# One buffer slot per head group for the attention rows, and row loads of 48 partitions

## The edit

`SLOTS` is 8, so that no row load waits for a slot. The three maximum rows move behind the 48 data rows and the three mask rows; the row loads carry the 48 data rows alone, and the constant rows are no longer stored to DRAM by SyncE: GpSimd stores the mask parts once and loads them straight into `kr`, and a fill and memsets give the rest, in two halves. The weight loads wait for the rows of group 2 (before: group 1), the clears for the rows of the last group. `high_at` has other places. In the scores the row slices end behind the rows in use.

```diff
-MAX_ROW = 0
-DATA_ROW = 3
-MASK_ROW = DATA_ROW + ROWS
-SLOTS = 4
+MASK_ROW = ROWS
+MAX_ROW = MASK_ROW + 3
+USED = MAX_ROW + 3
+SLOTS = B * NG
...
-        high_at = [6 + (11 * n) // 2 for n in range(in_units)]
+        high_at = [6 + 7 * n if n < 8 else 60 + 4 * (n - 8) for n in range(in_units)]
         low_at = [v + 3 for v in high_at]
...
-            def store_consts():
-
-                for m in range(3):
-                    sp.dma_start(k_rows_d[:, ROWS + m].rearrange("b h t -> b h t"),
-                                 mpart[:, m:m + 1, :].broadcast_to([B, H, IMG + S])).then_inc(masked, 16)
-                for b in range(B):
-                    sp.dma_start(q_rows_d[b, 0:DATA_ROW],
-                                 zero_row[:, :].rearrange("p (o t) -> p o t", o=1).broadcast_to([3, H, S])
-                                 ).then_inc(masked, 16)
...
-                if n >= SLOTS:
-                    sp.wait_ge(s_done, s_index(n - SLOTS + 1, 0))
                 for i in range(2):
                     heads = slice(g * G + i, (g + 1) * G, 2)
-                    q_to = slice(HALF * i, HALF * i + DATA_ROW + ROWS)
-                    k_to = slice(HALF * i + DATA_ROW, HALF * i + DATA_ROW + ROWS + 3)
-                    sp.dma_start(qr[q_to, n % SLOTS], q_rows_d[b, :, heads, :]).then_inc(qk_in[n % SLOTS], 16)
-                    sp.dma_start(kr[k_to, n % SLOTS], k_rows_d[b, :, heads, :]).then_inc(qk_in[n % SLOTS], 16)
+                    to = slice(HALF * i, HALF * i + ROWS)
+                    sp.dma_start(qr[to, n], q_rows_d[b, :, heads, :]).then_inc(qk_in[n], 16)
+                    sp.dma_start(kr[to, n], k_rows_d[b, :, heads, :]).then_inc(qk_in[n], 16)
...
             store_parts(0)
-            sp.wait_ge(mask_ready, 1)
-            store_consts()
             sp.wait_ge(filled, 2)
             sp.wait_ge(trimmed, 1)
-            sp.wait_ge(masked, 16 * (3 + B))
             rows_stored(0)
             load_rows(0)
             load_rows(1)
...
             rows_stored(1)
-            for n in range(groups):
+            sp.wait_ge(trimmed, 2)
+            for n in range(NG, groups):
+                load_rows(n)
+                store_max(n - NG)
+            for n in range(groups - NG, groups):
                 store_max(n)
-                if 0 < n and n + SLOTS - 1 < groups:
-                    load_rows(n + SLOTS - 1)
...
+            def place_mask(b):
+
+                for i in range(2):
+                    rows = slice(HALF * i + MASK_ROW, HALF * i + MASK_ROW + 3)
+                    pool.dma_start(kr[rows, b * NG:(b + 1) * NG, :, IMG:].rearrange("p s j t -> p (s j) t"),
+                                   mask_d[b].rearrange("m (o t) -> m o t", o=1).broadcast_to([3, NG * PAIRS, S])
+                                   ).then_inc(masked[b], 16)
...
-            pool.wait_ge(qk_in[1], 64)
+            pool.wait_ge(qk_in[2], 64)
             for n in range(W_RING):
                 load_weights(n)
+            pool.wait_ge(qk_in[groups - 1], 64)
             x0_clear = x0_d.rearrange("(h p n w) c -> h p n (w c)", h=2, p=P, w=CLEAR_RUN)
...
+            fill_slots(qr, 1, 1)
+            fill_slots(kr, 2, 1)
...
-                pe.wait_ge(qk_in[n % SLOTS], 64 * (n // SLOTS + 1))
+                pe.wait_ge(qk_in[n], 64)
+                pe.wait_ge(masked[b], 32)
```

More of the change, by code:

```diff
@@ L121, in sem @@
             return ctx.enter_context(nc.semaphore(name))
-        q_rows_d = dram("q_rows", (B, DATA_ROW + ROWS, H, S), BF16)
-        k_rows_d = dram("k_rows", (B, ROWS + 3, H, IMG + S), BF16)
+        q_rows_d = dram("q_rows", (B, ROWS, H, S), BF16)
+        k_rows_d = dram("k_rows", (B, ROWS, H, IMG + S), BF16)
+        mask_d = dram("mask_parts", (B, 3, S), BF16)
         FREE1 = 1 + 2 * B * S
@@ L150, in build @@
             mres = sb("mres", [B, S], F32, pre)
+            rows_sb = sb("rows_sb", [P, D], F32, pre)
+            mpart = sb("mpart", [B, 3, S], BF16, pre)
             vb_bc = sb("vb_bc", [P, D], F32, pre)
@@ L219, in build @@
             pimg = sb("pimg", [P, 2, S], F32, at)
-            mpart = sb("mpart", [B, 3, IMG + S], BF16, at)
-            zero_row = sb("zero_row", [3, S], BF16, at)
             fill = sb("fill", [P, 3], F32, at)
@@ L227, in build @@
             kr = sb("kr", [P, SLOTS, PAIRS, IMG + S], BF16, at)
-            rows_sb = sb("rows_sb", [P, D], F32, at)
             proj_sb = sb("proj_sb", [P, D], F32, at)
@@ L305, in build @@
         rows_out = [sem(f"rows_out{n}") for n in range(2 * B)]
-        fill_ready, filled, trimmed, masked, wqk_ready, own_ready = sems(
-            "fill_ready filled trimmed masked wqk_ready own_ready")
+        masked = [sem(f"masked{b}") for b in range(B)]
+        fill_ready, filled, trimmed, mask_stored, wqk_ready, own_ready = sems(
+            "fill_ready filled trimmed mask_stored wqk_ready own_ready")
         a_done, a_used, m_parts, s_done, exp_done, pv_done, o_ready, cnt_ready, slot_ready, tab_ready = sems(
@@ L503, in store_parts @@
                     n = 2 * b + i
-                    rows = k_rows_d[b, 0:ROWS] if i else q_rows_d[b, DATA_ROW:DATA_ROW + ROWS]
+                    rows = k_rows_d[b] if i else q_rows_d[b]
                     rows = rows.rearrange("(c d) h t -> (d h) c t", d=HD)
@@ L550, in store_max @@
                     to = HALF * i + MAX_ROW
-                    sp.dma_start(qr[to:to + 3, n % SLOTS], mrow[i:3 * G:2, n % 2, :]
-                                 ).then_inc(max_in[n % SLOTS], 16)
+                    sp.dma_start(qr[to:to + 3, n], mrow[i:3 * G:2, n % 2, :]).then_inc(max_in[n], 16)
             store_parts(0)
-            sp.wait_ge(mask_ready, 1)
-            store_consts()
             sp.wait_ge(filled, 2)
             sp.wait_ge(trimmed, 1)
-            sp.wait_ge(masked, 16 * (3 + B))
             rows_stored(0)
@@ L632, in _ @@
             for i in range(2):
-                pool.memset(fill[HALF * i + MAX_ROW:HALF * i + MAX_ROW + 3, 2:3], ONES2)
-                last = pool.memset(fill[HALF * i + 32:HALF * i + MASK_ROW + 3, 1:2], ONES2)
+                pool.memset(fill[HALF * i + 32:HALF * i + MASK_ROW + 3, 1:2], ONES2)
+                last = pool.memset(fill[HALF * i + 32:HALF * i + MAX_ROW + 3, 2:3], ONES2)
             step(last)
             for i in range(2):
-                last = pool.memset(fill[HALF * i + 32:HALF * i + MASK_ROW, 1:2], 0.0)
+                pool.memset(fill[HALF * i + 32:HALF * i + MASK_ROW, 1:2], 0.0)
+                last = pool.memset(fill[HALF * i + 32:HALF * i + MAX_ROW, 2:3], 0.0)
             last.then_inc(fill_ready, 1)
@@ L647, in _ @@
                 pool.memset(t[:, :, :], 0.0)
-            pool.memset(mpart[:, :, 0:IMG], 0.0)
-            pool.memset(zero_row[:, :], 0.0)
             step(pool.memset(early[:, 0:3], 0.0))
@@ L699, in _, with trim @@
             pool.wait_ge(mask_in, 16)
[L700 to L704, removed]
-            pool.wait_ge(filled, 2)
-            pool.memset(kr[MAX_ROW:MAX_ROW + 3, :, :, 1:IMG], 0.0)
-            pool.memset(kr[HALF + MAX_ROW:HALF + MAX_ROW + 3, :, :, 0:32], 0.0)
-            pool.memset(kr[HALF + MAX_ROW:HALF + MAX_ROW + 3, :, :, 33:IMG], 0.0).then_inc(trimmed, 1)
+            step(pool.tensor_copy(mpart[:, 0, :], mask_sb[:, :]))
+            step(pool.tensor_tensor(mres[:, :], mask_sb[:, :], mpart[:, 0, :], ALU.subtract))
+            step(pool.tensor_copy(mpart[:, 1, :], mres[:, :]))
+            pool.tensor_tensor(mpart[:, 2, :], mres[:, :], mpart[:, 1, :], ALU.subtract).then_inc(mask_ready, 1)
+            def place_mask(b):
[4 more added lines that the diff above has]
+                                   ).then_inc(masked[b], 16)
+            def trim(b):
+                mine = slice(b * NG, (b + 1) * NG)
+                pool.memset(kr[32:HALF, mine, :, 1:IMG], 0.0)
+                pool.memset(kr[HALF + 32:P, mine, :, 0:32], 0.0)
+                pool.memset(kr[HALF + 32:P, mine, :, 33:IMG], 0.0).then_inc(trimmed, 1)
+            pool.wait_ge(mask_ready, 1)
+            pool.dma_start(mask_d.rearrange("b m t -> b m t"), mpart[:, :, :]).then_inc(mask_stored, 16)
+            pool.wait_ge(filled, 2)
+            trim(0)
+            pool.wait_ge(mask_stored, 16)
+            place_mask(0)
+            pool.wait_ge(filled, 4)
+            trim(1)
+            place_mask(1)
             def load_weights(n):
@@ L796, in _, with fill_slots @@
             act.dma_start(uv_sb, uv_w).then_inc(uk_in, 16)
+            def fill_slots(t, col, b):
+                flat = t[:, b * NG:(b + 1) * NG].rearrange("p s j t -> p (s j t)").bitcast(F32)
+                act.activation(flat, fill[:, 0:1].broadcast_to([P, flat.shape[1]]), ACT.Identity,
+                               bias=fill[:, col:col + 1]).then_inc(filled, 1)
             act.wait_ge(fill_ready, 1)
             for t, col in ((qr, 1), (kr, 2)):
-                flat = t[:, :, :, :].rearrange("p s j t -> p (s j t)").bitcast(F32)
```

(21 more changed lines are left out.)

## What the kernel has to compute

```python
k = concatenate([k_img, k_word], axis=1); v = concatenate([v_img, v_word], axis=1)
scores = einsum('bhqd,bhkd->bhqk', q, k) / sqrt(8)
scores = where(kj <= qi + 1, scores, -10000) + mask
out = einsum('bhqk,bhkd->bhqd', softmax(scores), v) @ c_proj_w + c_proj_b
```

## Where the time went without the edit

| what | value |
|---|---|
| time, median of 3 runs | 404.05 us (403.57 to 404.99) |
| the profiled execution: its own time, its span | 404.37 us, 402.6 us |
| busy: TensorE, VectorE, ScalarE, GpSimd | 277.1, 263.8, 183.3, 126.9 us |
| granted TensorE clock, mean | 0.833 |
| DMA share, 30 to 40 us | 0.16 (49 GB/s) |
| DMA share, 50 to 60 us | 0.98 (343 GB/s) |
| DMA share, 60 to 70 us | 0.68 (271 GB/s), no engine busy |
| VectorE, TensorE busy, 80 to 140 us | 48.5, 52.1 us of 60 |
| image scores of successive groups start at | 79.7, 90.1, 101.2, 111.8, 123.2, 133.8, 145.5, 156.9 us |

### One profiled run, no edit

One profiled execution on the slowest core, in us unless ns is written; L12 is line 12 of the kernel. 1 busy time (PEld: TensorE's weight loads), 2 busy tenths in 40 slices (PEclk: granted clock), 3 DMA queues, 4 the chain that ended last, 5 costly groups with the idle time before them and its releaser, 6 DMA issues.

```text
span 402.6 us, 8615 instructions
## 1 busy us (share of the span) xinstructions
PE 277.1 (69%) x3005; PEld 191.1 (47%) x3005; DVE 263.8 (66%) x689; ACT 183.3 (46%) x405; POOL 126.9 (32%) x175
## 2 busy tenths in 40 slices
PE   3760720198887889765988999999961838299900
PEld 2450410054443444344988966766641816177700
DVE  4781840078888875868798677777748587368503
ACT  6240000077777856603665544555455406066602
POOL 8600300001111111286355232222221067217760
PEclk9955555589999999975999999999995659679975
DMA  5731796105444324136158611110003011312114
GB/s 180 273 92 51 263 346 255 62 15 143 147 145 150 101 69 112 53 103 235 47 179 273 192 42 28 31 36 25 15 22 111 1 39 48 85 42 77 40 43 156
DMA packets 25479, 43.56 MB, mean 108 GB/s; under 512 B 3869, under 2 KB 16620, under 8 KB 25310
## 3 DMA queue, kind: packets, MB, share of 16 engines
q0 software_dynamic: 8336, 26.47, 20.1%
q1 hardware_dynamic: 15998, 13.85, 11.3%
q10 hardware_dynamic: 1104, 2.70, 1.8%
HBM read 27.30 MB, written 15.60 MB: 107 GB/s over the span
## 4 chain that ended last, share of the span: by engine, by line
PE 39%; DVE 15%; SPq 12%; DMA 12%; POOL 9%; issue 7%; ACT 4%; ACTq 1%; POOLq 0%; DVEq 0%
PE pair L1228 8%; POOL y_rows L787 6%; SPq L543 5%; DMA qr<-mrow 4%; POOL x_slots L733 4%; SPq L544 4%; PE bank L1249 4%; PE pair L1198 3%; PE bank L1096 3%; DVE w_sb L1493 2%; DMA back<-y_rows 2%; DVE mA L1555 2%; PE bank L1071 2%; DMA q_rows<-zero_row 2%; DVE mA L1561 2%
## 5 line engine op out<-in xcount | busy, mean ns | idle before, releaser
L716 POOL DMA_DIRECT2D w_ring<-in_L_ffn_W_dram x24 | 18.4, 770 | 137.5 <-DVE w_sb L1493 108.0
L861 ACT ACTIVATE p_ring<-bank 128x512 f32<-128x512 f32 x80 | 43.3, 597 | 19.7 <-PE bank L1079 19.3
L880 ACT ACTIVATE h<-pair,cols 128x128 f32<-128x128 f32 x108 | 30.6, 376 | 41.6 <-PE pair L1198 32.4
L1038 PE MATMUL pair<-kr,qr 64*128 64x128 bf16 (+3 forms) x128 | 23.1, 347 | 35.6 <-DMA kr<-k_rows 28.2
L733 POOL DMA_INDIRECT x_slots<-sent,slot x32 | 34.7, 1084 | 38.1 <-DVE slot L1815 19.2
L1555 DVE TENSOR_REDUCE mA<-pair 128x4 f32<-128x512 f32 (+1 forms) x16 | 15.3, 957 | 40.3 <-PE pair L1044 40.2
L1228 PE MATMUL pair<-w_sb,h 128*128 x180 | 41.3, 379 | 0.0
L771 POOL DMA_INDIRECT y_rows<-y_sb,id_now x19 | 21.0, 1105 | 57.2 <-DVE y_sb L1709 43.6
L1561 DVE TENSOR_REDUCE mA<-pair 128x2 f32<-128x768 f32 (+1 forms) x32 | 34.0, 1086 | 4.6 <-PE pair L1044 4.6
L1493 DVE SCALAR_TENSOR_TENSOR w_sb<-w_ring,w_sb 128x1024 f16<-128x1024 f32 x24 | 29.2, 1216 | 0.2 <-ACT w_sb L835 0.2
L855 ACT ACTIVATE pimg<-bank 128x512 f32<-128x512 f32 x8 | 4.8, 597 | 53.2 <-PE bank L1057 53.0
(11 more groups left out here) (312 smaller groups left out, 646.0 us busy)
## 6 DMA issues: line engine op xcount, KB each, us to landing
w_ring<-in_L_ffn_W_dram POOLq DMA_DIRECT2D x24, 512.0 KB, 5.9
x_slots<-w_sb POOLq DMA_DIRECT2D x2, 2064.0 KB, 19.4
fc_sb<-in_L_ffn_c_fc_dram POOLq DMA_DIRECT2D x4, 512.0 KB, 5.6
cp_sb<-in_L_ffn_c_proj_dram POOLq DMA_DIRECT2D x4, 512.0 KB, 6.8
back<-y_rows SPq DMA_DIRECT2D x8, 256.0 KB, 3.3
kr<-k_rows SPq DMA_DIRECT2D x16, 114.8 KB
qr<-q_rows SPq DMA_DIRECT2D x16, 102.0 KB
x_slots<-w_sb ACTq DMA_DIRECT2D x1, 1290.0 KB, 6.8
```

The lines of the kernel that those rows point to most:

```text
L861: act.activation(p_ring[:, w % P_RING, 0:width], bank(4 + v % 3)[:, 0:width], ACT.Exp).then_inc(exp_done, 1)
L880: ins = act.activation(to[:, c * P:(c + 1) * P], got[:, c * P:(c + 1) * P], ACT.Gelu, bias=cols[:, bass.ds(e * HC + (bias_row + c), 1)], s ...
L1038: mm(to[:, i, at:at + n_keys], qr[rows, n % SLOTS, pr, t * P:(t + 1) * P], kr[rows, n % SLOTS, pr, IMG:IMG + n_keys], start=True, stop=Fal ...
```

## Expected

One DMA queue was taken to bound the kernel between 40 and 80 us. 404 - 28.5 (earlier image scores) + 5 (waits from clears) - 1 (tile halving) = 379.5 us; predicted 380 us, 8 in 10 between 370 and 392.

## On the chip

New time over old: 0.9312, so faster.

The changed kernel takes 376.58 us (median of 4 runs, 375.23 to 379.08) against 404.52 us before: a ratio of 0.9312, 95% interval 0.9246 to 0.9377, some 28 us less. The profiled execution took 377.70 us with a span of 376.0 us. The ratios of the experiments are against runs of the kernel before made beside them (medians 404.7 and 405.5 us), and leave its slow executions out.

The account below looks back on a forecast made before the run.

Parts of the forecast that it names:

- That one DMA queue bounds the kernel between 40 and 80 us, and that freeing it moves everything behind it: SyncE's queue before the loop: freeing it starts image scores 28 to 29 us earlier, all of it on the path.
- That the row loads stood behind the weight loads and the clears: SyncE's queue: group 3's row loads stand in issue about 20 us behind four weight loads and two 2 MB clears.
- That the first image scores start near 51 us: Ahead of the loop: VectorE ends groups 0 and 1 near 49 us, image scores begin near 51, from 79.7.
- That 5 us are given back by the clears in the loop: In the loop: 4 MB of clears ahead of the fifth weight tile cost an estimated 5 us of waits.
- the 1 us of the halves: Halving two tiles fewer while VectorE reduces maxima, later ones beside the exponentials, gives about 1 us.
- The slower case: In the loop: clears freeze it 21 us, the weight wait adds 10, giving 406 us; slower had chance 0.03.

## Looking back

### Why the range held the time, and which steps of the prediction failed

The prediction said 380 us, 370 to 392; measured were 376.6 us.

*That one DMA queue bounds the kernel between 40 and 80 us, and that freeing it moves everything behind it*: right. The first image scores started at 79.7 us and now start at 46.1 us, and 24.8 of these 33.6 us lie between the first scores and the first image scores, where the queue was jammed.

*That the row loads stood behind the weight loads and the clears, and that the change frees them by holding the clears back, with the 48 partitions as one of three parts*: here the step failed as an explanation. The main cause of the measured gain is the number of partitions of a row load. With the 51-partition loads alone put back the changed kernel took 407.6 us, the whole gain gone (some 5 us of that run's delay are its own extra stores and waits). With the loads alone cut into 48 and 3 partitions the kernel before took 387.8 us: 16 to 18 us less than the kernel before in the same runs (median 405.5 us, ratio 0.9596), of 28 us in all, from one edit, clears and constants untouched. Holding the clears back alone gave the kernel before 6 to 8 us (397.1 us), and undoing it in the changed kernel cost nothing that shows (374.6 us in two runs). Clears and weights made the jam long; it arose because the loads crept. While little else than row loads moved, the DMA share was 0.20 before, the work of about 3 of 16 engines, at 72 GB/s, and 0.77 to 0.83 after, at 213 to 228 GB/s. The trace before said so: the four loads of group 0, of about 108 KB each, took from 31.7 to 40.4 us with only the loads of group 1 and a store of parts behind them in the queue, and the DMA share from 30 to 40 us was 0.16. The prediction gave the loads no slowness of their own; it had them stand behind other traffic.

The Trainium skill, page "DMA: Bandwidth & Descriptors", section "Why a DMA increments its semaphore by 16 and not by 1", gives a rule that fits: a DMA from SyncE's queue runs on the largest number of engines, 16 at most, that divides the slowest dimension on both sides. By it that is 3 for 51 rows (3 x 17) and 16 for 48. The traces agree in the mean share: 0.20 x 16 = 3.2 engines with 51 rows, in two kernels, and 12 to 13 with 48, far over 3 though short of 16.

*That the first image scores start near 51 us*: mis-sized by 5 us. The first scores began at 31.6 us where 33.5 was reckoned. VectorE was done with groups 0 and 1 at 46.4 us where 49 was reckoned, after 13.9 us of work as forecast, and the image scores did not come 2 us behind that: they began at 46.1 us, as the row of maxima had landed by then and TensorE did not wait for it, where it had waited 5.5 us before. The gain ahead of the loop was 33.6 us, not 28.5.

*That 5 us are given back by the clears in the loop, less 1 us for the halves of the tiles moved to the last groups*: the net of 4 us was close. The loop, from the first group's image scores to the last group's, became 4.4 us longer in all, 81.6 against 77.2 us, with the fifth weight tile behind the clears as the wait that shows (it landed 14.8 us after the clears were issued, and ScalarE waited 2.8 us). The clears are the cause: with them put back early the loop took 76.0 us, 5.6 us less, though the first image scores then came 4.4 us later, and the two nearly cancelled. These 76.0 us are 1.2 us less than before, but that this is the 1 us of the halves was not run alone. The new places of the tiles are worth more as a cushion against the wait for the fifth tile: with the old ones ScalarE waited 12.05 us, the loop took 88.4 us and the kernel 381.5 us, within an interval that overlaps. The slower case, a loop frozen for 21 us, did not come.

*Behind the loop*, for which the prediction's sum has no term, 2.6 us were lost: 248.3 us from the last group's image scores to the end against 245.7 before. The cause is open. With the old places it took 244.0 us, with the clears put back early 248.4; but with loads of 51 partitions it took 245.1 us at the new places. TensorE's granted clock was 0.81 on the mean of a stretch of 10 us there (136 to 146 us) that ran at 1.00, its 2.4 GHz level, before (165 to 175 us); yet it was 0.80 in the same stretch (147.5 to 157.5 us) of the kernel before with its loads cut, which took 244.7 us. So neither the places nor that fall of the clock is shown to cost the 2.6 us.

That the number came so close is in part luck. The prediction priced the jam as a whole, which the change removes whichever of its parts does it; and the 5.1 us too few ahead of the loop were more than half made up by the 2.6 us behind it and 0.4 us in it.

Open: how the last 11 us, between the kernel before with its loads cut (387.8 us) and the changed one (376.6 us), divide among the constants taken out of the queue (its loads still started at 31.6 us, against 23.1), the small loads of three rows left in it, the eight slots, the new places, and the store of maxima, which took 13.9 us beside weights and clears. These parts were not run alone.

### What to carry to other kernels

Before blaming traffic for a slow DMA, read the DMA share of a stretch in which it runs alone. Here a share of 0.20 beside a queue that stood in issue meant that the transfers themselves were slow, and the number of partitions, not of bytes, was to be changed. A load of 51 partitions can be cut into one of 48 and one of 3, which alone gave 16 to 18 us here, or the three odd rows can be filled on the chip, as the changed kernel does; padding 51 up, and other counts, were not run. A bulk clear moved out of one jam makes another where its own queue has something urgent behind it.

### What was not expected of the hardware

A load of 6% fewer rows (48 for 51) moved at three times the rate (213 to 228 for 72 GB/s), and its issue took 0.43 in place of about 1.4 us. Before, the first four loads took 0.25 to 0.38 us in issue and the next four 1.3 to 1.7: once a few loads were outstanding, the issue time was the sign that the transfers were slow. The two stores of maxima of one group, 6 KB each to three partitions, had landed only 13.9 us after the second went out, beside weights and clears, in the kernel before with its loads cut; in the changed kernel, issued from 42.7 us on with no clear under way, they had landed by 46.1 us.
